# Opening the first row of both row groups with 42 of 49 source tiles at a change of step, in a graph kernel that multiplies by a matrix of edge counts

## The chip, the core and the metric

The kernel runs on one core of one Trainium2 chip (trn2). The metric is the device time of one execution in microseconds (us). The engines are named PE (TensorE matmul), PEld (TensorE weight load), DVE (VectorE), ACT (ScalarE), POOL (GpSimd) and SP (SyncE, which issues the transfers); a trailing q, as in SPq, is an engine's instruction queue.

## The reference

A graph of 6,250 nodes (padded to 49 tiles of 128) with 206,250 directed edges goes through two layers. Layer 0 gates messages by edge attributes and layer-normalises. Layer 1, where the change lies, is a five-step propagation over the same edges plus a loop on every node:

```python
deg = segment_sum(ones, col)              # degree by destination
w = rsqrt(deg)[row] * rsqrt(deg)[col]
def step(h):                              # 5 times, from h = x
    m = segment_sum(w[:, None] * h[row], col)
    return 0.2 * m + 0.8 * x              # ALPHA = 0.8
```

The last output is x plus the h of the fifth step, 48 features a node.

## The kernel before

Layer 0 fills the first 2,026 us or so and leaves in DRAM `counts_d`, a dense matrix of edge counts: 49 rows of blocks, each of 49 blocks of 128 x 128 in an 8-bit float, 784 KB a row. Layer 1 keeps the scaled node values in `acc` and, as a high and a low part in 16-bit floats, in `u_hl[:, it % 2]` (two copies, one read by this step, one written for the next). A step `it` multiplies the whole matrix by `u_hl`.

Row by row: destination row j needs 49 matmuls, one for each source tile t, which add up in one region of PSUM (`start` at t = 0, `stop` at t = 48). Rows are taken in rounds of seven (`RING = 7`, `ROUNDS = 7`), since the ring holds seven rows, and each round in two groups (`PARTS`): rows 0 to 3 go to PSUM tile `ps_u[0]`, rows 4 to 6 to `ps_u[1]`.

- **SP** (L1397, L1399) loads row n + 7 into the slot of row n once PE has raised `d_free` for row n; each slot's landing raises its own semaphore `d_in[j]`. All loads are in row order in one queue.
- **PE** (L1476 to L1492) waits at the start of a step for `d_u`, then runs the rounds; a group waits for its PSUM tile (`d_bank[k]`), a row for its load (`d_in[j]`). All in program order.
- **ACT** (L1460) copies the low halves of a finished group out of PSUM to `low_sum`.
- **DVE** (L1564 to L1574) adds the high halves (and with that gives PSUM back, `d_bank[k]`), then four more steps end in the high and low part of `u_hl` for the next step (L1572, L1574). `d_dve` counts ten of these for every round. At a step's end DVE waits for its last and raises `d_u`.

The matmul of the next step's tile t reads `u_hl` of row t. The rows of the last round of a step are rows 42 to 48; those of the rounds before are rows 0 to 41. In the first step the moving operand has 97 columns (one more sums the counts), in the other four 96.

Of the kernel before, what the change touches and what calls it, by code (L numbers as in the profile page):

```python
# [8 lines left out]
P = 128  # L9
N, H, R, G, T, E = 6250, 48, 40, 32, 119, 206250  # L10
TILES = -(-N // P)
# [39 lines left out]
RING = 7  # L51
# [7 lines left out]
def gnn_kernel(nc, x, src, dst, dist, attr, attr_t, mult_n, types, w1t, b1, w2e, emb, emb_t, adapt_t, gamma, beta,  # L59
               edge_pairs, dst_rows, dst_heads, dst_rounds, mult_rows, out):  # L60
    ctx = ExitStack()
    with ctx:
        stage = [ctx]

        def sb(name, shape, dt=F32):
            return stage[0].enter_context(nc.sbuf_tensor(name, shape, dt))

        def pb(name, shape):
            return stage[0].enter_context(nc.psum_tensor(name, shape, F32))

        def sem(name):
            return ctx.enter_context(nc.semaphore(name))

        def tiles(ap):
# [71 lines left out]
        s_mark = sem("s_mark")  # L146
# [16 lines left out]
        d_in = [sem(f"d_in{j}") for j in range(RING)]  # L163
        d_lo, d_bank = ([sem(f"d_{n}{k}") for k in range(2)] for n in ("lo", "bank"))
        d_free, d_u, d_dve, d_sq, d_ac, d_chk, d_same, d_ok = (
            sem("d_" + n) for n in ("free", "u", "dve", "sq", "ac", "chk", "same", "ok"))
# [20 lines left out]
        def either(engine, flag, if_so, if_not):  # L187
            way = engine.value_load(flag[:], min_val=0, max_val=1)  # L188
            with engine.If(way > 0):
                if_so()  # L190
            with engine.If(way < 1):
                if_not()
# [84 lines left out]
        def ids_across(pe, ps_seg, seg, ready, n, done):  # L277

            pe.wait_ge(ready, n)
            for c in range(4):  # L280
                last = nc.tensor.matmul(ps_seg[:, c, :], seg[:, c:c + 1].to_broadcast([P, P]), ident[:],
                                        start=True, stop=True)
            last.then_inc(done, 1)
# [1069 lines left out]
        with ExitStack() as st:  # L1353
# [5 lines left out]
            ring = sb("ring", [P, RING, TILES * P], F8)  # L1359
            u_hl = sb("u_hl", [P, 2, TILES, 2 * H + 2], F16)  # L1360
# [5 lines left out]
            ps_u = [pb(f"ps_u{k}", [P, 4, 2 * H + 1]) for k in range(2)]  # L1366
# [18 lines left out]
            ROUNDS = TILES // RING  # L1385
            PARTS = ((0, 4), (4, 3))
# [89 lines left out]
            @block.tensor  # L1476
            def _(pe):
                def with_matrix():
                    for it in range(STEPS):
                        pe.wait_ge(d_u, it + 1)  # L1480
                        with pe.Fori(0, ROUNDS) as r:
                            n = r + it * ROUNDS
                            for k, (j0, nj) in enumerate(PARTS):
                                pe.wait_ge(d_bank[k], n + 1)
                                for j in range(j0, j0 + nj):
                                    wide = 2 * H + (1 if it == 0 else 0)
                                    pe.wait_ge(d_in[j], n * 16 + 16)
                                    pe.sem_inc(s_mark, 1)
                                    for t in range(TILES):
                                        last = nc.tensor.matmul(ps_u[k][:, j - j0, 0:wide], ring[:, j, t * P:(t + 1) * P],  # L1490
                                                                u_hl[:, it % 2, t, 0:wide], start=(t == 0), stop=(t == TILES - 1))
                                    last.then_inc(d_free, 1)  # L1492

                def over_edges():
                    for p in range(L1PASSES):
                        with pe.Fori(0, QUADS) as q:
                            n = q + p * QUADS
                            ids_across(pe, ps_seg, seg, b_idx, n + 1, b_seg)
                            pe.wait_ge(b_eq, n + 1)
                            pe.wait_ge(b_gath[p], 64 * q + 64)  # L1500
                            for c in range(4):
                                last = nc.tensor.matmul(ps_sum[:, c, 0:H], same[:, c, :], ug[:, c, :], start=True, stop=True)
                            last.then_inc(b_sum, 1)

                with_matrix()
                pe.wait_ge(d_chk, 1)
                nc.tensor.matmul(ps_same[:], ones1[:], same_d[:], start=True, stop=True).then_inc(d_same, 1)  # L1507
                pe.wait_ge(d_ok, 1)
                either(pe, dense, lambda: pe.sem_inc(s_mark, 1), over_edges)
# [157 lines left out]
```

## Time and profile before

| | |
|---|---|
| median of 3 runs | 2611.59 us (2610.87 to 2617.03) |
| the profiled execution | 2611.02 us |
| its span, first to last instruction | 2609.3 us |
| PE busy | 2071.4 us, 79% of the span |
| matmuls of layer 1's steps (L1490) | 12005 |
| their rows in the chain that ended last | 21% of the span |

The span is what all times of rows count from. Matmuls overlap in the array: the duration of one (208 ns) is several times the distance between two starts, so the pace is to be read from counts in a stretch. A count of a stretch takes in the matmuls that are under way at its left edge.

### The profile page before, as it was taken

The page shows a single profiled execution, that of the slowest core. Times are in us where ns is not written, and L with a number is a line of the kernel's source. Part 1 is how long each engine was busy: PE and PEld are TensorE (multiplying, and loading weights), DVE is VectorE, ACT ScalarE, POOL GpSimd, SP SyncE. Part 2 cuts the span into 40 slices and gives each one's busy share as a digit, 9 for nine tenths or more (in the row PEclk, how much of TensorE's full clock was granted, in tenths as well). Part 3 has the DMA queues.
Part 4 walks back from the last instruction along what each step waited for, and adds up shares of the span by engine and source line. Part 5 has one row for each costly group of instructions (what it writes and reads, how often), then busy time and mean ns, then how long its engine had stood idle before and what let it go on. Part 6 is the DMA issues. An engine that isn't in the chain of part 4 may idle for free. (4 is left out here: it accounts for less than half of the span.)

```text
span 2609.3 us, 80300 instructions
## 1 busy us (share of the span) xinstructions
PE 2071.4 (79%) x31661; PEld 1727.2 (66%) x31661; DVE 1547.0 (59%) x3058; ACT 709.0 (27%) x1662; POOL 1138.4 (44%) x923
## 2 busy tenths in 40 slices
PE   1302699899999898989898999666662799999997
PEld 1300477676767676667676776555652799999996
DVE  4627876666666676767666776687878322222223
ACT  0204233333333333333333334333332100000000
POOL 3770277777777777877777777100000000000000
PEclk9999956555555565655656555576665899999998
DMA  7981021122121121122112221333230899999996
GB/s 231 364 170 29 9 58 58 58 58 58 58 58 57 56 59 58 58 58 59 57 57 59 58 59 58 109 109 101 85 109 34 329 361 346 341 373 347 373 348 221
DMA packets 149120, 361.96 MB, mean 139 GB/s; under 512 B 68521, under 2 KB 76553, under 8 KB 148601
## 3 DMA queue, kind: packets, MB, share of 16 engines
q1 hardware_dynamic: 119072, 312.84, 34.4%
q0 software_dynamic: 29776, 45.27, 6.8%
q8 instruction: 198, 3.24, 0.5%
q14 instruction: 74, 0.61, 0.1%
HBM read 255.83 MB, written 102.19 MB: 137 GB/s over the span
## 5 line engine op out<-in xcount | busy, mean ns | idle before, releaser
L825 POOL DMA_INDIRECT by_tile<-outrow,sidx x404 | 511.1, 1265 | 215.1 <-issue 120.4
L1490 PE MATMUL ps_u<-u_hl,ring 128*128 128x96 f16 (+1 forms) x12005 | 538.4, 208 | 71.2 <-DVEq L1551 57.3
L829 POOL DMA_INDIRECT ag<-in_attr,kept x404 | 494.9, 1225 | 212.4 <-DVE kept L1139 90.2
L1490 PEld LDWEIGHTS ps_u<-u_hl,ring 128*128 128x128 fp8e4 x12005 | 537.8, 98 | 71.8 <-issue 71.8
L874 ACT ACTIVATE full<-counts 128x392 fp8e4<-128x392 f32 x800 | 354.2, 495 | 720.0 <-PE counts L934 710.1
L934 PEld LDWEIGHTS counts<-hot_tile,hot_low 64*128 64x128 f16 x6400 | 273.9, 112 | 243.5 <-issue 120.6
L934 PE MATMUL counts<-hot_tile,hot_low 64*128 64x49 f16 x6400 | 318.6, 209 | 134.3 <-DVE hot_mult L1086 90.2
L940 PE MATMUL ps_tot<-hot_mult,hot_low 128*128 128x98 f16 x3200 | 277.1, 266 | 9.1 <-issue 9.1
L940 PEld LDWEIGHTS ps_tot<-hot_mult,hot_low 128*128 128x128 f16 x3200 | 235.1, 131 | 22.3 <-issue 10.2
L1083 DVE TENSOR_TENSOR hot_low<-cols,e_low 128x2048 f16<-128x2048 f16 x200 | 243.6, 1218 | 0.0
L1094 DVE TENSOR_TENSOR hot<-cols,place 128x4096 f16<-128x4096 f16 x101 | 230.7, 2284 | 0.0
L1086 DVE TENSOR_TENSOR hot_mult<-hot_tile,e_mult 128x784 f16<-128x784 f16 x400 | 207.2, 559 | 0.0
L1564 DVE TENSOR_TENSOR t_sb<-ps_u,low_sum 128x192 f32<-128x192 f32 x70 | 23.1, 331 | 292.3 <-ACT low_sum L1460 292.3
L1005 PE MATMUL bank_d<-attr_sb,w1s 40*48 40x512 f32 x202 | 188.1, 1032 | 0.0
L947 PE MATMUL bank_a<-facts,hot 128*128 (+1 forms) x3232 | 171.3, 172 | 1.5
L993 PEld LDWEIGHTS bank_a<-w2s,hid 49*128 49x128 f32 x808 | 143.7, 265 | 37.4 <-issue 37.4
L1125 DVE CAST sidx<-pos_f 128x4 int32<-128x4 f32 x101 | 18.3, 181 | 252.4 <-PE bank_a L947 144.9
L1460 ACT ACTIVATE low_sum<-ps_u 128x192 f32<-128x192 f32 x70 | 21.7, 310 | 531.3 <-PE ps_u L1490 531.3
L947 PEld LDWEIGHTS bank_a<-facts,hot 128*128 128x128 f16 x3232 | 140.9, 102 | 30.1 <-issue 1.9
L993 PE MATMUL bank_a<-w2s,hid 49*128 49x48 f32 x808 | 158.1, 353 | 0.9 <-ACT hid L906 0.9
L1248 POOL MEMSET zero<- 128x3200 f32 x1 | 2.8, 2764 | 340.6 <-POOLq L514 340.6
L955 PEld LDWEIGHTS bank_b<-dwin,hot_dst 128*128 128x128 bf16 x1212 | 80.6, 140 | 98.1 <-issue 95.7
(273 smaller groups left out, 2465.9 us busy)
## 6 DMA issues: line engine op xcount, KB each, us to landing
ring<-counts_d SPq DMA_DIRECT2D x245, 784.0 KB, 5.9
counts_d<-full SPq DMA_DIRECT2D x50, 784.0 KB
by_tile<-zrows SPq DMA_DIRECT2D x14, 1848.0 KB, 19.4
win<-by_tile SPq DMA_DIRECT2D x98, 264.0 KB, 2.9
ag<-in_attr,kept POOLq DMA_INDIRECT x404
by_tile<-outrow,sidx POOLq DMA_INDIRECT x404
dwin<-by_dst SPq DMA_DIRECT2D x101, 60.0 KB
by_dst<-drow SPq DMA_DIRECT2D x1, 2940.0 KB, 23.5
```

The source lines that it names most:

```text
L825: pool.indirect_dma_start(by_tile[c // 2][:, :], bass.IndirectOffsetOnAxis(ap=sidx[:, b, c:c + 1], axis=0), outrow[:, b, c, :], None).then ...
L829: pool.indirect_dma_start(ag[:, b, c, :], None, attr, bass.IndirectOffsetOnAxis(ap=kept[:, b, c:c + 1], axis=0)).then_inc(f_gath[b], 16)
L874: last = nc.scalar.activation(full[:, slot, h, :, w0:w0 + 8], counts[:, i, 0:8 * TILES].rearrange("p (w t) -> p t w", w=8), ACT.Copy, scal ...
L934: last = nc.tensor.matmul(counts[:, w // 8, (w % 8) * TILES:(w % 8 + 1) * TILES], hot_low[edges, t % 2, w // 2, :, w % 2], hot_tile[edges, ...
L940: nc.tensor.matmul(ps_tot, hot_low[:, t % 2, w // 2, :, w % 2], hot_mult[:, t % 2, w // 2, :, :, w % 2], start=False, stop=False)
L947: last = nc.tensor.matmul(ps_moved[:, c, :], hot[:, k // 2, (c % 2) * P:(c % 2 + 1) * P, k % 2], facts[:, at(q * (2 * BATCH) + k), :].rear ...
L993: last = nc.tensor.matmul(ps_gate[:, c, :], hid[:, c * P:(c + 1) * P], w2s[:], start=True, stop=True)
L1005: nc.tensor.matmul(ps_h[0:H, :], w1s[:], attr_sb[:], start=True, stop=True).then_inc(f_h, 1)
L1083: V.tensor_tensor(hot_low[:, t % 2], columns(half, P), pairs(e_low[:, bass.ds(col, WPT)], half, P), ALU.is_equal)
L1086: last = V.tensor_tensor(hot_mult[:, t % 2, :, k], hot_tile[:, t % 2], pairs(e_mult[k][:, bass.ds(col, WPT)], half, TILES), ALU.mult)
L1094: V.tensor_tensor(hot[:], columns(BATCH, ROOM), pairs(flat[:, bass.ds((i + 3) * (2 * BATCH), 2 * BATCH)], BATCH, ROOM), ALU.is_equal).then ...
L1490: last = nc.tensor.matmul(ps_u[k][:, j - j0, 0:wide], ring[:, j, t * P:(t + 1) * P], u_hl[:, it % 2, t, 0:wide], start=(t == 0), stop=(t = ...
```

## The change

PE's program for layer 1's steps is written anew; nothing else is. For the second to the fifth step the first round is taken out of the loop. At its start PE no longer waits for `d_u` but for `d_dve` to show all rounds but the last of the step before, which is rows 0 to 41 of the new `u_hl`. It then opens row 0 in `ps_u[0]` with source tiles 0 to 41, opens row 4 in `ps_u[1]` with source tiles 0 to 41, then waits for `d_u`, adds source tiles 42 to 48 to row 0, does rows 1 to 3 whole, adds tiles 42 to 48 to row 4, and does rows 5 and 6 whole. The loop runs over the other six rounds as before. The first step is as it was.

```diff
+                    def begin(it, n, k, j0):
+                        pe.wait_ge(d_bank[k], n + 1)
+                        pe.wait_ge(d_in[j0], n * 16 + 16)
+                        products(it, n, j0, j0, k, 0, TILES - RING)
+
+                    def row_group(it, n, k, j0, nj, begun):
+                        if not begun:
+                            pe.wait_ge(d_bank[k], n + 1)
+                        for j in range(j0, j0 + nj):
+                            first = TILES - RING if begun and j == j0 else 0
+                            if not first:
+                                pe.wait_ge(d_in[j], n * 16 + 16)
+                                pe.sem_inc(s_mark, 1)
+                            products(it, n, j, j0, k, first, TILES).then_inc(d_free, 1)
+
                     for it in range(STEPS):
-                        pe.wait_ge(d_u, it + 1)
-                        with pe.Fori(0, ROUNDS) as r:
-                            n = r + it * ROUNDS
+                        if it == 0:
+                            pe.wait_ge(d_u, 1)
+                        else:
+                            pe.wait_ge(d_dve, (it * ROUNDS - 1) * 10)
                             for k, (j0, nj) in enumerate(PARTS):
...
+                                begin(it, it * ROUNDS, k, j0)
+                            pe.wait_ge(d_u, it + 1)
+                            for k, (j0, nj) in enumerate(PARTS):
+                                row_group(it, it * ROUNDS, k, j0, nj, True)
+                        with pe.Fori(1 if it else 0, ROUNDS) as r:
+                            for k, (j0, nj) in enumerate(PARTS):
+                                row_group(it, r + it * ROUNDS, k, j0, nj, False)
```

`products(..., t0, t1)` is the old loop over source tiles with bounds. On PE, at the change from one step to the next, the program of before reads as follows (ps_u0 and ps_u1 are the two PSUM tiles, d_in0 to d_in6 the seven landings; the first two rows end the old step's loop):

```order
L1481 REGISTER_ALU
L1481 COMPARE_AND_BRANCH
L1481 UNCONDITIONAL_BRANCH [waits d_u]
L1481 ISA
L1487 ISA [waits d_bank0]
L1490 MATMUL ps_u0<-u_hl,ring 128x96 [waits d_in0]
L1490 MATMUL ps_u0<-u_hl,ring 128x96 x48
```

The same place on PE after the change:

```order
L1511 REGISTER_ALU
L1511 COMPARE_AND_BRANCH
L1482 MATMUL ps_u0<-u_hl,ring 128x96 [waits d_in0,d_bank0,d_dve]
L1482 MATMUL ps_u0<-u_hl,ring 128x96 x41
L1482 MATMUL ps_u1<-u_hl,ring 128x96 [waits d_in4,d_bank1]
L1482 MATMUL ps_u1<-u_hl,ring 128x96 x41
L1482 MATMUL ps_u0<-u_hl,ring 128x96 [waits d_u]
L1482 MATMUL ps_u0<-u_hl,ring 128x96 x6
L1482 MATMUL ps_u0<-u_hl,ring 128x96 [waits d_in1]
```

The wait for d_u has moved from ahead of the first matmul to behind the 84th, and a wait for the landing d_in4 now stands behind 42 matmuls where it stood behind 196. Further on in the same PE program, the new first round ends and the loop is entered:

```order
L1482 MATMUL ps_u1<-u_hl,ring 128x96 x7
L1482 MATMUL ps_u1<-u_hl,ring 128x96 [waits d_in5]
L1482 MATMUL ps_u1<-u_hl,ring 128x96 x48
L1482 MATMUL ps_u1<-u_hl,ring 128x96 [waits d_in6]
L1482 MATMUL ps_u1<-u_hl,ring 128x96 x48
L1511 UNCONDITIONAL_BRANCH
L1511 ISA
L1497 ISA [waits d_bank0]
L1482 MATMUL ps_u0<-u_hl,ring 128x96 [waits d_in0]
```

The branch into the loop stood behind the wait for d_u, in PE's pause; it now stands between two rounds of matmuls.

## Rows read from the trace of the kernel before

**Rows 1.** The page, costliest groups: busy us, mean ns | idle before.

```profile
L1490 PE MATMUL ps_u<-u_hl,ring 128*128 128x96 f16 (+1 forms) x12005 | 538.4, 208 | 71.2 <-DVEq L1551 57.3
```

**Rows 2.** Waits of PE and SP's queue, 2100 to 2600: total us, times, longest.

```profile
PE ps_u L1490 <- DVEq L1576: 14.0, 4, 3.7
...
SPq L1397 <- PE ps_u L1490: 330.5, 211, 6.6
```

**Rows 3.** Chain that ended last, the five steps' matmuls: start us, us.

```profile
2036.96 110.46 PE ps_u L1490 x2401
...
2151.11 106.77 PE ps_u L1490 x2401
...
2261.30 107.92 PE ps_u L1490 x2401
...
2372.62 106.82 PE ps_u L1490 x2401
...
2482.83 106.51 PE ps_u L1490 x2401
```

**Rows 4.** The same chain between the second and third step, and first to second.

```profile
2257.89 0.30 ACT low_sum L1460
...
2258.22 0.32 DVE t_sb L1564
...
2260.46 0.32 DVE u_hl L1574
2260.78 0.03 issue
2260.81 0.03 DVEq L1576
2260.84 0.46 issue
...
2147.87 0.16 DVE col_sum L1563
2148.03 0.23 DVE t_sb L1564
...
2150.29 0.32 DVE u_hl L1574
...
2150.67 0.44 issue
```

**Rows 5.** Stretches: length, busy us (count) by engine, PEclk, DMA share, GB/s.

```profile
core 0: us, PE busy (x) PEld busy (x) DVE busy (x) ACT busy (x) POOL busy (x), PEclk, DMA share, GB/s
2147.42:2151.11 3.69, 0.01 (x1) 0.04 (x2) 1.91 (x7) 0.29 (x1) 0.00 (x0) 0.99 0.97 377
2151.11:2154.44 3.33, 3.33 (x43) 3.33 (x44) 0.00 (x0) 0.00 (x0) 0.00 (x0) 0.50 0.28 115
2154.44:2169.46 15.02, 15.02 (x347) 15.02 (x345) 2.97 (x9) 0.62 (x2) 0.00 (x0) 1.00 0.84 286
2166.35:2256.45 90.10, 90.10 (x2063) 90.10 (x2061) 23.39 (x72) 3.73 (x12) 0.00 (x0) 1.00 0.98 374
2257.88:2261.30 3.42, 0.00 (x1) 0.03 (x2) 1.84 (x6) 0.29 (x1) 0.00 (x0) 0.85 0.96 365
2261.30:2267.08 5.78, 5.78 (x73) 5.78 (x74) 0.00 (x0) 0.00 (x0) 0.00 (x0) 0.50 0.38 122
```

**Rows 6.** Loads into slot 4 around the four step changes: issue, then landing.

```profile
L1399 SPq DMA_DIRECT2D ring<-counts_d x1: 333/333/333, 2143.2 to 2143.2; - x1
...
DMA to landing us min/median/max: 5.6/5.6/5.6
...
L1399 SPq DMA_DIRECT2D ring<-counts_d x1: 333/333/333, 2253.8 to 2253.8; - x1
...
DMA to landing us min/median/max: 5.9/5.9/5.9
...
L1399 SPq DMA_DIRECT2D ring<-counts_d x1: 333/333/333, 2365.1 to 2365.1; - x1
...
DMA to landing us min/median/max: 5.4/5.4/5.4
...
L1399 SPq DMA_DIRECT2D ring<-counts_d x1: 332/332/332, 2475.4 to 2475.4; - x1
...
DMA to landing us min/median/max: 6.5/6.5/6.5
```

**Rows 7.** The ring's loads, 42 at full pace and the first seven.

```profile
L1399 SPq DMA_DIRECT2D ring<-counts_d x42: 332/333/333, 2381.0 to 2468.9; - x42
...
DMA to landing us min/median/max: 5.4/6.0/6.7
...
L1399 SPq DMA_DIRECT2D ring<-counts_d x7: 358/443/643, 2025.9 to 2029.0; - x7
...
DMA to landing us min/median/max: 4.5/8.9/12.9
```

**Rows 8.** Transfers, 2151.1 to 2181.1: busy tenths in 40 slices, and instruction loads.

```profile
DMA  8300005599999898999969978999999999879999
...
q8 instruction: 2, 0.03, 0.5%
```

**Rows 9.** Stretches in layer 0, columns as in group 5.

```profile
1751.70:1755.10 3.40, 2.16 (x64) 1.85 (x59) 3.23 (x7) 1.19 (x3) 0.00 (x0) 1.00 0.40 142
1755.10:1758.50 3.40, 0.48 (x16) 0.48 (x16) 3.37 (x7) 0.00 (x0) 0.00 (x0) 1.00 0.54 158
```

More of the change, by code:

```diff
@@ L1478, in with_matrix, with products @@
                 def with_matrix():
+                    def products(it, n, j, j0, k, t0, t1):
+                        wide = 2 * H + (1 if it == 0 else 0)
+                        for t in range(t0, t1):
+                            last = nc.tensor.matmul(ps_u[k][:, j - j0, 0:wide], ring[:, j, t * P:(t + 1) * P],
+                                                    u_hl[:, it % 2, t, 0:wide], start=(t == 0), stop=(t == TILES - 1))
+                        return last
+                    def begin(it, n, k, j0):
+                        pe.wait_ge(d_bank[k], n + 1)
+                        pe.wait_ge(d_in[j0], n * 16 + 16)
+                        products(it, n, j0, j0, k, 0, TILES - RING)
@@ L1479, in with_matrix @@
                     for it in range(STEPS):
-                        pe.wait_ge(d_u, it + 1)
-                        with pe.Fori(0, ROUNDS) as r:
-                            n = r + it * ROUNDS
+                        if it == 0:
+                            pe.wait_ge(d_u, 1)
+                        else:
+                            pe.wait_ge(d_dve, (it * ROUNDS - 1) * 10)
                             for k, (j0, nj) in enumerate(PARTS):
[L1484 to L1492, printed above, removed]
+                                begin(it, it * ROUNDS, k, j0)
+                            pe.wait_ge(d_u, it + 1)
+                            for k, (j0, nj) in enumerate(PARTS):
+                                row_group(it, it * ROUNDS, k, j0, nj, True)
```

## The prediction

> **What bounds the kernel now.** I first asked whether layer 1's steps, about a fifth of the span, wait for PE or for the matrix rows. The waits of PE from 2100 to 2600 hold no transfer at all: PE waited four times, 14.0 us together, each time for DVE's end of a step, while SP's queue waited 330.5 us for PE to free slots [rows 2]. So PE sets the pace, and the loads run in its shadow. The chain that ended last says the same: five unbroken pieces of 2401 matmuls, with a tail of small operations between them [rows 3, 4]. A group of matmuls has a mean of 208 ns each [rows 1], but the pace is in the stretches: 90.10 us at the full clock hold 2063, of which 5 were under way at the left edge (208 ns over the pace), so 2058 in 90.10, 43.8 ns each, 2.145 us a row and 15.02 a round [rows 5].
>
> A step's piece at that pace would be 2401 x 43.8 = 105.1 us, plus 0.16 by which the last matmul outlasts one interval: 105.3. The four pieces that follow a change of step are longer, 106.77, 107.92, 106.82 and 106.51 [rows 3]. The stretches show why: after the pause the granted clock is 0.50, that is 1.2 GHz, with 43 matmuls in 3.33 us, and 73 in 5.78 us after the second pause; then 1.00 again, and at once 347 less the edge in 15.02 us, the full pace [rows 5]. So a change of step costs twice: PE's pause, and the slow start behind it.
>
> **The change part by part.** Call T the end of a step's last matmul: 2147.42, 2257.88, 2369.22, 2479.44 (start plus length) [rows 3].
>
> *The pause.* From T to the next piece's start: 3.69, 3.42, 3.40 and 3.39, sum 13.9 us [rows 3]. Without a pause the next matmul starts 0.04 behind the last start and not behind its end, 0.16 each, 0.65 more. The most that can go is 14.55 us.
>
> *The slow start.* 106.77 + 107.92 + 106.82 + 106.51 = 428.0, less 4 x 105.3 = 421.2: 6.8 us [rows 3, 5]. If PE doesn't pause, the clock has no reason in this trace to fall: from 2166.35 to 2256.45 it is 1.00 throughout, and the low grants of this stage follow the pauses [rows 5]. I count all 6.8. The Trainium skill, "TensorE: Matmul & The Clock Gate", "What's actually happening", says that the throttled state is the default and that activity releases it; the trace agrees. The same page says that for modelling the ramp's cost is under 1% of a typical span and not to be fitted closely; by that the term would be left out and the gain be 14.55 less the wait below. It is small here too, 0.26% of the span, yet a third of the gain, so I follow the rows.
>
> *What now fills the pause.* The openings are no extra matmuls, only 84 of the same, 84 x 0.0438 = 3.68 us of work from T - 0.12 to T + 3.56. The wait for `d_u` behind them: DVE's last operation ended at T + 2.90 at the second change (2260.46 + 0.32) and at T + 3.19 at the first, and PE's first matmul came 0.46 and 0.44 us after DVE's queue was through, at T + 3.42 and T + 3.69 [rows 4]. Those 0.45 us contained the loop's entry, which is now elsewhere, so the true answer lies between T + 3.0 and T + 3.42, in time for T + 3.56; after the first step, with its additional sum, between 3.25 and 3.69. Cost 0 to 0.13, taken as 0.
>
> *The bank.* Opening row 4 needs DVE to have read `ps_u[1]`: 2258.22 + 0.32, T + 0.7, at the first change 2148.26, T + 0.8 [rows 4]. PE gets there at T + 1.72 (42 matmuls of 0.0438 from T - 0.12). Free.
>
> *Row 4's load.* This is the new wait. Slot 4 is refilled when the old row 4 (row 46) ends, about 4.1 us before T, and PE now wants it at T + 1.72 and not behind four rows. The four loads were issued at 2143.2, 2253.8, 2365.1 and 2475.4 and took 5.6, 5.9, 5.4 and 6.5 [rows 6]: landed at T + 1.4, 1.8, 1.3 and 2.5. To that comes the time from the signal to the matmul, 0 to 0.46 by [rows 4]; that PE's queue was refilled in time at all other rows lets me take 0.2. The waits are then 0, 0.3, 0 and 1.0, sum 1.3 us. Behind that wait in PE's program stand rows 0 to 3, though their loads are in, so it is time lost on the path. Bounds: all four loads as fast as 5.4 [rows 7] cost 0; all four as slow as 6.7 with 0.46 cost (6.7 - 4.1 + 0.46 - 1.72) = 1.3 each, 5.4 us. Nothing before T is changed, so the four loads should be nearly what they were.
>
> *Slots freed later.* Row 0 now ends at T + 3.9, its slot is wanted again a round later at T + 14.9: 11 us for a load of 6.0. Row 4's slot keeps a round's 13. Free. ACT and DVE get their first group at T + 10.3, when DVE has long been idle.
>
> *Code.* PE's program grows by a round of some 690 instructions (343 matmuls with as many weight loads) for each of four steps. In the two rounds after a change two pieces of code were loaded, 0.5% of 16 engines in 30 us, so about 1.2 us each [rows 8], and from 2154.44 on both rounds ran at the full pace [rows 5]. The load is hidden behind code already there. Taken as 0. The loop's entry, now between rounds, is like the loop's return, which the 90.10 us contain six times without a visible gap [rows 5].
>
> Sum: 14.55 + 6.8 - 1.3 = 20.05. The profiled execution took 2611.02, so 2591.0. The median shown, 2611.59, lies 0.6 above it, within the runs' scatter; I give 2591.2.
>
> **Rivals.**
>
> *The short wait costs the clock (0.06).* If 1 us at row 4's load is enough for a low grant, the 6.8 us stay: 2598. Against it: in layer 0, PE was busy for only 2.16 of 3.40 us and the clock was still 1.00 in the stretch after [rows 9]; a pause of 1.0 us leaves PE busier than that.
>
> *The loop's entry stalls for code (0.08).* If the branch from the new round into the loop, in mid flow, waits for a piece of code, it costs one load of 1.2 us [rows 8] at each of four places, 4.8 us: 2596. It decides if the loop's start isn't among the instructions already there. For it speaks only that this code has never been entered without a pause ahead; against it the full pace of the loop's returns. The Trainium skill, "Runtime: NRT & Kernel Launch", "Instruction fetch mechanics", states that a taken branch whose target is outside the current two pages (of 256 instructions each) forces a fetch before execution goes on. A round here is longer than two such pages, and its returns show no stall, so the trace does not agree as far as it goes; hence the small chance.
>
> *The transfers become the bound (0.05).* At PE's full pace the DMA engines are 0.98 busy at 374 GB/s [rows 5], and after each pause they had idle slices in which the ring was full [rows 8]. If they need those breaks, PE's gain comes back as waits for `d_in`, and the time stays near 2611. Against it: 42 loads in a row at full pace took 5.4 to 6.7 us without PE waiting once [rows 2, 7], and the first seven, issued from 2025.9 to 2029.0, landed from 2030.4 to 2041.9, 1.92 us a row, where PE needs 2.145 [rows 7].
>
> *Slower: row 4's load is far too late (0.03).* PE is stuck in front of row 4 with rows 0 to 3 loaded. At a load time of L the wait is L - 4.1 + 0.2 - 1.7. With the 12.9 us that the seventh load of the burst took [rows 7] it is 7.3, four times 29 us, against 21.35 gained: 2619. It decides from 5.3 us a wait, L = 10.9. That needs a queue several rows deep; at T only two or three rows are outstanding.
>
> **How the numbers follow.** The forecast has a chance of 0.78; alone it would lie between 2589 (no wait for row 4, and half a us of scatter) and 2595.5 (5.4 us of waits). The range takes in both milder rivals, the clock and the code: 2589.0 to 2598.5, and leaves out the bound by transfers, the slower case and a little scatter. What a measurement can tell from no change is about 0.3%, 7.8 us. All of the first three cases gain more, 0.92; within 0.3% are the transfers, 0.05; slower is the last, 0.03.
>
> **What the changed profile would show.** Four step changes where the chain goes from matmul to matmul, with at most about 1 us of idle PE, released by the ring's load and placed behind 42 matmuls, and no wait for DVE's end of step. A granted clock of 1.00 from the first step's start to the end of the fifth. From the end of one step's last matmul to the next, 105.1 us and the short wait, where there were 110 to 111. If I am wrong it will be by idle time ahead of the 43rd matmul (the load, with the clock's grant telling whether it cost more), ahead of the 85th (`d_u`), or at the loop's entry 343 matmuls in (code), or by single waits for loads in every round (transfers).

## The result and the profile after

The changed kernel takes 2592.17 us (median of 6 runs, 2588.25 to 2598.74) against 2612.93 for the kernel before (6 runs, 2610.11 to 2617.03). The ratio is 0.9923, 95% interval 0.9909 to 0.9938; of 2612.93 that is 20.1 us less, between 16.2 and 23.8. The profiled execution took 2590.87 us, its span is 2589.1.

The page's row of the steps' matmuls, and PE's waits from 2036 to 2570 (line waited for, total us, times, longest), against [rows 1, 2]:

```profile
L1482 PE MATMUL ps_u<-u_hl,ring 128*128 128x96 f16 (+1 forms) x12005 | 531.6, 206 | 61.1 <-DVEq L1572 57.2
...
PE ps_u L1482 <- issue: 3.2, 7, 1.1
PE ps_u L1482 <- DMA ring<-counts_d: 0.7, 1, 0.7
```

The four waits for DVE's end of step, 14.0 us, are gone. One wait for the ring's load has come, and seven that the profile puts down to nothing it shows ("issue"). The stretches of the four steps that the change touches, columns as in [rows 5]:

```profile
2143.58:2249.09 105.51, 105.32 (x2406) 105.19 (x2404) 27.35 (x85) 4.37 (x14) 0.00 (x0) 1.00 0.98 372
2249.09:2358.19 109.10, 105.92 (x2406) 105.32 (x2404) 27.30 (x84) 4.36 (x14) 0.00 (x0) 1.00 0.97 362
2358.19:2463.46 105.27, 105.24 (x2406) 105.12 (x2403) 27.30 (x84) 4.37 (x14) 0.00 (x0) 1.00 0.98 375
2463.46:2569.00 105.54, 105.27 (x2405) 105.16 (x2402) 27.29 (x84) 4.36 (x14) 0.00 (x0) 1.00 0.88 338
```

The clock is at its upper level, 2.4 GHz, throughout these four steps. Three steps are within 0.5 us of the 105.1 us that 2401 matmuls need at the full pace; the third step of the five lost 4 us more. The chain that ended last shows where (start us, us, what):

```profile
2245.20 6.41 DMA ring<-counts_d
2251.60 0.14 issue
2251.74 17.07 PE ps_u L1482 x386
2268.80 0.65 issue
2269.45 5.69 PE ps_u L1482 x126
2275.14 0.46 issue
2275.59 5.72 PE ps_u L1482 x127
2281.31 1.09 issue
2282.41 0.38 PE ps_u L1482 x5
2282.78 0.32 issue
2283.10 77.08 PE ps_u L1482 x1757
```

The first two pieces are the wait for row 4's load. The load was issued at 2245.20, landed 6.41 us later, and PE went on 0.14 us after that, behind its 42nd matmul. The other four stand behind the 428th, 554th, 681st and 686th matmul of the step, three of them in the middle of a row, where the program waits for nothing, and the last, close behind another, at the loop's first return. The first three lie 126 and 127 matmuls apart, some 254 instructions of PE, two for each matmul. Below, such an idle time of PE is a **code stall**, and a **piece** of code is one 16 KB packet on the queue that the profile lists as `q8 instruction`; the experiments show that the two belong together.

For all that follows, the **stage** is layer 1's 12005 matmuls, from the first start to the last end. Before, it runs from 2036.96 to 2589.33, 552.4 us. After:

```profile
L1482 PE MATMUL ps_u<-u_hl,ring x12005: 202/207/285, 2033.7 to 2569.0; 128*128 128x96 f16 x157, 128*128 128x97 f16 x40
```

Starts run from 2033.7 to 2569.0, with 0.2 for the last matmul 535.5 us: the stage gained 16.9 us. The other 3.3 us between the two profiles are in layer 0, which the change doesn't touch: layer 1's first matmul came at 2037.0 before and at 2033.7 after. In all twelve profiles of this study it lies between 2030.8 and 2043.2. A stall below is given from start to start of two matmuls, less the pace of 0.044; that is 0.16 more than the idle time in a row.

### The profile page after: what moved, and what is told of

It is laid out like the page before. It is cut to its first block and busy times, and to the rows that moved or that the text cites. A ratio compares the mean times of both kernels' runs of the same rounds, so it can differ in the third digit from the quotient of the medians.

```text
span 2589.1 us, 80284 instructions
## 1 busy us (share of the span) xinstructions
PE 2060.1 (80%) x31661; PEld 1712.0 (66%) x31661; DVE 1547.8 (60%) x3058; ACT 709.9 (27%) x1662; POOL 1142.8 (44%) x923
## 5 line engine op out<-in xcount | busy, mean ns | idle before, releaser
L829 POOL DMA_INDIRECT ag<-in_attr,kept x404 | 501.6, 1242 | 212.5 <-DVE kept L1139 90.4
L1482 PE MATMUL ps_u<-u_hl,ring 128*128 128x96 f16 (+1 forms) x12005 | 531.6, 206 | 61.1 <-DVEq L1572 57.2
L1482 PEld LDWEIGHTS ps_u<-u_hl,ring 128*128 128x128 fp8e4 x12005 | 530.4, 98 | 62.2 <-issue 62.1
L940 PEld LDWEIGHTS ps_tot<-hot_mult,hot_low 128*128 128x128 f16 x3200 | 232.4, 130 | 22.2 <-issue 10.5
```

Of the source, the lines that this page charges most:

```text
L829: pool.indirect_dma_start(ag[:, b, c, :], None, attr, bass.IndirectOffsetOnAxis(ap=kept[:, b, c:c + 1], axis=0)).then_inc(f_gath[b], 16)
L940: nc.tensor.matmul(ps_tot, hot_low[:, t % 2, w // 2, :, w % 2], hot_mult[:, t % 2, w // 2, :, :, w % 2], start=False, stop=False)
```

## The experiments

**The written-out round without the openings.** The changed kernel without `begin`:

```diff
-                            pe.wait_ge(d_dve, (it * ROUNDS - 1) * 10)
-                            for k, (j0, nj) in enumerate(PARTS):
-                                begin(it, it * ROUNDS, k, j0)
...
-                                row_group(it, it * ROUNDS, k, j0, nj, True)
+                                row_group(it, it * ROUNDS, k, j0, nj, False)
```

> Edit: nothing is opened ahead; PE waits for d_u at the start of a step as before the change, but the first round of steps 2 to 5 stays written out ahead of the loop. So it has the changed kernel's code and the old pauses. By stage I mean layer 1's 12005 matmuls, first start to last end: 552.4 us before, 535.5 after the change. Theory, the stalls of 0.4 to 1.3 us without a releaser in the changed kernel are PE waiting for its own instructions, which it runs through in a straight line for two rounds: some stalls stay here, fewer, since the pause and the slow start give the loading a lead; stage 552.4 to 556, and five instruction loads a step where there were three. Rival, the stalls come from the opened rows or from the ring's transfers at full pace: none here, stage 552.4.

The stage took 550.3 us. PE in the third step, from its first matmul on (start, us, how many, idle before):

```profile
2266.19 24.37 PE L1482 MATMUL ps_u<-u_hl,ring 128*128 128x96 f16 x553 [3.11 <-DVEq L1594]
2291.90 7.29 PE L1482 MATMUL ps_u<-u_hl,ring 128*128 128x96 f16 x162 [1.34 <-issue]
```

A stall of 1.5 us behind the 553rd matmul with nothing opened ahead: the openings are not its cause. In steps 2 to 5 the stalls sum to 2.0 us, and each step loads its code in 5 or 6 pieces, as in the changed kernel, where the kernel before loads 2 or 3. The stage is shorter than I had it because one slow start is missing, which takes some 2.5 us off, and because the pauses are shorter: 13.4 us together, less the pace, against 14.6 before. The loop's entry no longer stands in them. Ahead of these two full-length pauses the work was the same, yet the first left the clock at 1.00 and the second was followed by 0.50 within the stretch:

```profile
2262.90:2266.19 3.29, 0.18 (x5) 0.06 (x2) 1.84 (x6) 0.29 (x1) 0.00 (x0) 1.00 0.98 364
2266.19:2281.20 15.01, 15.01 (x343) 15.01 (x344) 2.05 (x6) 0.33 (x1) 0.00 (x0) 1.00 0.86 289
2372.80:2376.13 3.33, 0.21 (x5) 0.09 (x3) 1.84 (x6) 0.29 (x1) 0.00 (x0) 1.00 0.97 369
2376.13:2391.14 15.01, 15.01 (x308) 15.01 (x309) 2.05 (x6) 0.33 (x1) 0.00 (x0) 0.89 0.74 256
```

**The changed kernel with light loads.** From the second step on a load brings 4 blocks of 49, and the other 45 of a slot keep what they held, so this kernel doesn't compute the reference's steps 2 to 5:

```diff
-                            sp.dma_start(ring[:, j, :].bitcast(U8), counts_d[at].rearrange("b p c -> p (b c)")).then_inc(d_in[j], 16)
+                            w = TILES * P if it == 0 else 4 * P
+                            sp.dma_start(ring[:, j, 0:w].bitcast(U8), counts_d[at, :, 0:w].rearrange("b p c -> p (b c)")).then_inc(d_in[j], 16)
```

> Edit of the changed kernel: from the second step on, each load into the ring brings 4 of a row's 49 blocks, and the rest of the slot keeps old rows, so the product of steps 2 to 5 is another one; number and order of loads, waits and matmuls are the same. It takes away 92% of the ring's traffic in steps 2 to 5. If the stalls in mid row are instruction loads held up by the ring's traffic: none in steps 2 to 5, no wait for row 4 either, stage 531.3. If instructions arrive too slowly at full pace whatever else moves: stalls stay, stage 534 to 535.

The stage took 531.8 us. Steps 2 to 5:

```profile
2151.50:2256.59 105.09, 105.09 (x2405) 105.09 (x2403) 27.32 (x85) 4.35 (x14) 0.00 (x0) 1.00 0.13 31
2256.59:2361.71 105.12, 105.12 (x2406) 105.12 (x2404) 27.25 (x84) 4.34 (x14) 0.00 (x0) 1.00 0.13 32
2361.71:2466.79 105.08, 105.08 (x2405) 105.08 (x2403) 27.25 (x84) 4.35 (x14) 0.00 (x0) 1.00 0.13 31
2466.79:2571.86 105.07, 105.07 (x2404) 105.07 (x2402) 27.25 (x84) 4.34 (x14) 0.00 (x0) 1.00 0.11 28
```

Each of these steps is at the pace of PE, without one stall, with the same program of PE and as many pieces of code. Here is the traffic of the first 35 us of the third step, in the changed kernel and then here (packets, MB, share of 16 engines):

```profile
q1 hardware_dynamic: 2219, 12.34, 94.1%
q8 instruction: 5, 0.08, 0.9%
```

```profile
q1 hardware_dynamic: 2304, 1.05, 12.4%
q8 instruction: 6, 0.10, 1.2%
```

So PE can run through new code at full pace; it stalls when the code's loads have to share the DMA engines with the ring's. The pieces show in what way. The first 24 us of the second step, in the changed kernel and then here:

```profile
q8 instruction: 3, 0.05, 0.7%
```

```profile
q8 instruction: 4, 0.07, 1.3%
```

A piece is not moved more slowly beside the ring's data: its packet took 0.9 to 1.1 us in steps 2 to 5 of the changed kernel and 0.9 to 1.4 here. It begins later. In that second step the pieces ended 6.5, 13.2, 19.7 and 25.6 us behind the step's first matmul in the changed kernel and 5.7, 11.3, 17.0 and 22.2 here. PE uses up 256 instructions in 5.6 us. The light loads keep up with that; beside the full ring a piece came every 6.3 us (median of steps 2 to 5; 5.6 here), and PE caught up with them behind the 609th matmul. In the first step, whose loads are whole in this kernel too, one stall of 0.5 us stood behind the 321st matmul.

**Two rounds written out.** One more straight round ahead of the loop:

```diff
+                            for k, (j0, nj) in enumerate(PARTS):
+                                row_group(it, 1 + it * ROUNDS, k, j0, nj, False)
-                        with pe.Fori(1 if it else 0, ROUNDS) as r:
+                        with pe.Fori(2 if it else 0, ROUNDS) as r:
```

> Edit of the changed kernel: two rounds are written out ahead of the loop instead of one, the loop runs over the other five. A third straight round of new code at full pace. Theory (PE outruns the loading of its code): 7 or 8 loads of code a step, and stalls in the third round too; their sum in steps 2 to 5 at least 1.5 times the 4.0 us of the changed kernel, stage 537 to 542. Rival (the stalls belong to the entry into the loop alone): one stall more or less, stage 535.5.

The stage took 540.8 us. PE in its second step:

```profile
2140.42 27.31 PE L1482 MATMUL ps_u<-u_hl,ring 128*128 128x97 f16 x616
2168.10 5.63 PE L1482 MATMUL ps_u<-u_hl,ring 128*128 128x96 f16 x125 [0.37 <-issue]
2174.80 5.74 PE L1482 MATMUL ps_u<-u_hl,ring 128*128 128x96 f16 x127 [1.07 <-issue]
2181.36 5.69 PE L1482 MATMUL ps_u<-u_hl,ring 128*128 128x96 f16 x126 [0.81 <-issue]
2187.23 2.95 PE L1482 MATMUL ps_u<-u_hl,ring 128*128 128x96 f16 x64 [0.18 <-issue]
```

In this step, once the first stall has come, one follows every 125 to 127 matmuls to the end of the loop's first turn; in the third and fourth it is three in a row at that distance. The code stalls of steps 2 to 5 sum to 8.6 us against 4.0 in the changed kernel, 2.2 times for one and a half times the new code. The stalls are not a matter of the loop's entry: one alone, of 0.3 us in the fifth step, stands at the entry itself, two matmuls behind another.

**One body, only row 0 opened.** The written-out round goes back into the loop, whose body (PE of the kernel before, with `d_dve` waited for ahead of the loop) reads

```diff
+                                for j in range(opened):
+                                    pe.wait_ge(d_in[j], n * 16 + 16)
+                                    pe.sem_inc(s_mark, 1)
+                                    products(it, j, j0, k, 0, TILES - RING)
+                                if opened:
+                                    pe.wait_ge(d_u, it + 1)
```

> Edit: the first round is not written out; the loop over all seven rounds has one body that opens row 0 with 42 tiles, then waits for d_u, then finishes row 0. Row 4 isn't opened. Code as long as before the change. The 42 matmuls cover 1.84 us of PE's pause, so about 1.5 us of pause are left at each of four changes. If a pause of 1.5 us leaves the clock at full: stage 530.9 + 6 = 537. If it costs the clock as the long pause did: 537 + 6.9 = 544. Theory of instruction loads: no stalls in mid row, three loads a step. Rival (stalls from openings or transfers at full pace): stalls of some 4 us in all, stage 541.

The stage took 536.3 us, so one of the two openings gives nearly as much as both. The third step's start:

```profile
2252.83 3.08 PE L1482 MATMUL ps_u<-u_hl,ring 128*128 128x96 f16 x67
2257.10 1.09 PE L1482 MATMUL ps_u<-u_hl,ring 128*128 128x96 f16 x21 [1.19 <-DVEq L1591]
```

```profile
2253.90:2257.10 3.20, 2.01 (x47) 1.86 (x44) 1.84 (x6) 0.29 (x1) 0.00 (x0) 1.00 0.99 372
2257.10:2272.10 15.00, 15.00 (x343) 15.00 (x344) 2.97 (x9) 0.62 (x2) 0.00 (x0) 1.00 0.95 340
```

The four pauses (1.7, 1.4, 1.4 and 1.4 us from start to start) left the clock at 1.00, and of code stalls there were 0.4 us in steps 2 to 5, 0.3 of them at the loop's first return in the fifth step, though the code is no longer than before the change.

**One body, both rows opened, groups of 3 and 4 rows.** The body of the next kernel, with this line besides:

```diff
-            PARTS = ((0, 4), (4, 3))
+            PARTS = ((0, 3), (3, 4))
```

> Edit: the loop over seven rounds has one body that opens the first row of both groups and then waits for d_u, nothing is written out twice, and the groups are rows 0 to 2 and 3 to 6 (PARTS = ((0, 3), (3, 4))), so that the second opened row's slot is refilled one row earlier, 6.3 us ahead of the end of a step. Theory (instruction loads, and row 4's load): both losses of the changed kernel go, the second row's load lands about at the end of the step, 1.7 us before it is wanted; DVE's last group is 4 rows wide, 0.3 us longer, so d_u may cost 0.1 a step. Stage 530.9 to 531.5, against 535.5 changed; time about 2612 - 21 = 2590 to 2591, 4 below the changed kernel on like terms. Rival (stalls from transfers at full pace): stage 535 or more.

The expectation failed. The stage took 537.3 us, and the time was 2599.68 us (6 runs) against 2614.68 (11 runs), ratio 0.9945, interval 0.9928 to 0.9962. PE in the third step:

```profile
2250.80 18.15 PE L1482 MATMUL ps_u<-u_hl,ring 128*128 128x96 f16 x405
2269.42 1.77 PE L1482 MATMUL ps_u<-u_hl,ring 128*128 128x96 f16 x37 [0.47 <-issue]
```

The wait stands behind the opening of row 0 not only at a step's start but in any round: 17 of them, up to 0.9 us and 6.5 us together. One code stall of 0.6 us came in the fourth step. Row 3, the second opened, has seven matmuls left when its turn comes and is finished 0.3 us behind row 2, so two slots come free almost together and the second load queues behind the first. All loads from 2050 to 2560:

```profile
DMA to landing us min/median/max: 4.9/6.8/8.9
```

In the changed kernel that median is 6.0. By slots, the loads into slots 0 to 2 have medians of 6.0 to 6.3 here, those into slot 3 of 7.4, between 6.2 and 8.3. The queue doesn't recover at once: slots 4 to 6 have 7.6, 7.4 and 7.2. My 1.7 us of slack were worked out with a load of 6; at 7.4 half a us is left, at 8.3 none.

**One body, both rows opened, groups as in the change.** `row_in(j, n)` waits for the landing of row j:

```diff
+                            for k, (j0, nj) in enumerate(PARTS):
+                                pe.wait_ge(d_bank[k], n + 1)
+                                row_in(j0, n)
+                                products(it, j0, j0, k, 0, TILES - RING)
+                            pe.wait_ge(d_u, it + 1)
+                            for k, (j0, nj) in enumerate(PARTS):
+                                for j in range(j0, j0 + nj):
+                                    if j > j0:
+                                        row_in(j, n)
+                                    products(it, j, j0, k, TILES - RING if j == j0 else 0, TILES).then_inc(d_free, 1)
```

> Edit: the loop with one body of uniform34, but with the groups of the changed kernel, rows 0 to 3 and 4 to 6, so that in each of the 35 rounds row 4 is opened behind row 0. The wait for row 4's load, four times in the changed kernel, now comes in every round. Rows 3 and 4 are finished 0.3 us apart, so their loads queue behind each other, as in uniform34 where the second took 7.4 to 7.8 us: the wait is 7.6 - 4.1 + 0.2 - 1.7, about 2.0 us a round, 68 us over 34 rounds; by the changed kernel's own load time of 5.9 it would be 0.3 a round, 10 us. Stage 595 by the first, 541 by the second. Pauses of 1.4 to 1.7 us left the clock at full in uniform1; if 2.0 us every 15 us cost it here, 10 us or more on top.

The stage took 588.8 us, nearer to the first of the two figures, 595, than to 541:

```profile
PE ps_u L1482 <- issue: 47.5, 34, 3.0
```

34 waits of 1.4 us of idle time on average, with a median of 6.9 us for the loads into slot 4, not the 7.6 of the expectation. So the wait for row 4 is real. In the change, where the openings come once in seven rounds, slot 4's load at a change of step is issued 2.1 us behind that of slot 3, and the wait is smaller; here it follows 0.7 us behind. Three of these pauses were followed by a grant of 0.50, at 2064.4, 2549.1 and 2600.3.

**One body, rows 0 and 1 opened on three PSUM tiles.** PE of the kernel above, with the opening loop over the first two groups, and

```diff
-            PARTS = ((0, 4), (4, 3))
+            PARTS = ((0, 1), (1, 3), (4, 3))
```

ACT and DVE are changed too: they take three groups a round, and the semaphores between them and PE count 3 groups and 15 operations a round instead of 2 and 10.

> Edit: the loop over seven rounds has one body, written once, that opens row 0 and row 1 with 42 tiles each and then waits for d_u. Each opened row needs a PSUM tile of its own, so the groups are row 0, rows 1 to 3 and rows 4 to 6, on three PSUM tiles; DVE and ACT do three groups a round instead of two. Row 1's slot is refilled 10.7 us ahead of the end of a step, so even a load of 8.9 us is there in time. Theory (the changed kernel still loses to row 4's load and to its own code's loading): code is no longer than before the change, both losses go, up to 1 us of stalls may stay since three loads of code a step are left; stage (first matmul start to last end of layer 1) 530.9 to 532, against 535.5 changed and 552.4 before; time about 21 us below before. Rival (what stays is owed to PE at full pace against the ring's transfers): stage 535 or more, as in uniform34.

The stage took 533.0 us, 1.0 more than I allowed and 2.5 less than the changed kernel's. No step waits behind its 42nd or 84th matmul; what is left are stalls of the code's kind, 2.5 us, for instance in the fourth step:

```profile
2363.83 13.82 PE L1482 MATMUL ps_u<-u_hl,ring 128*128 128x96 f16 x309
2378.78 1.38 PE L1482 MATMUL ps_u<-u_hl,ring 128*128 128x96 f16 x28 [1.12 <-issue]
```

So three pieces of code a step are enough to stall PE when no pause stands ahead of them. The time was 2592.26 us (6 runs, 2587.07 to 2604.66) against 2610.36 (11 runs), ratio 0.9934, interval 0.9913 to 0.9955.

**The same kernels once more.**

> Edit: none, the changed kernel once more, to see how far its stalls and layer 0's length scatter. If the stalls depend on where the code's loads meet the ring's: other sizes at about the same matmuls (42, 553, 609, 681 of a step), sum 3 to 6 us, stage 534 to 538. Time before minus 17 to 20 us. Layer 1's first matmul started at 2037.0, 2033.7, 2042.8, 2037.6, 2040.3 and 2034.4 in the six profiles so far, so it may lie anywhere from 2033 to 2043.

Stage 535.5 us again: 0.8 us of waits behind the 42nd matmul, 2.9 of code stalls in steps 2 to 5, and 0.5 in the first step. The stalls stood behind five of the same six matmuls (428, 571, 609, 681 and 686, not 554), with other sizes. Time 2594.10 us (6 runs), on the same chip as the kernel on three PSUM tiles, ratio 0.9934, interval 0.9919 to 0.9948.

> Edit: none, three_groups once more. If its 533.0 us of stage, 2.5 less than the changed kernel's 535.5 in two profiles, is more than chance, the stage is again between 531.5 and 534, with at most 3 us of stalls and none at the 43rd or 85th matmul of a step.

Stage 532.6 us, stalls 2.8, none behind the 42nd or 84th matmul. The stage on three PSUM tiles is shorter in two profiles of two; the time of the whole kernel can't tell it from the changed kernel's (0.9934 both).

> Edit: none, the kernel before once more, for the scatter of what the change takes away. The four pauses should be 3.4 to 3.9 us again (start to start), as in unrolled_only. Whether each is followed by a slow start is not sure any more: in unrolled_only the second of four pauses of 3.3 us was not. Stage (first matmul start to last end of layer 1) 550 to 553; the changed kernel's 535.5 was the same in two profiles.

Stage 552.6 us; pauses of 3.9, 3.6, 3.6 and 3.6 us from start to start, and all four slow starts were there.

| kernel | stage, us | waits or pauses behind the 42nd matmul, steps 2 to 5 | code stalls, steps 2 to 5 |
|---|---|---|---|
| before (two profiles) | 552.4, 552.6 | none (pause ahead of the first) | 0, 0 |
| changed (two profiles) | 535.5, 535.5 | 1.1, 0.8 | 4.0, 2.9 |
| written-out round alone | 550.3 | none (pause ahead of the first) | 2.0 |
| light loads | 531.8 | 0 | 0 |
| two rounds out | 540.8 | 1.8 | 8.6 |
| one body, row 0 | 536.3 | 5.7 | 0.4 |
| three groups (two profiles) | 533.0, 532.6 | 0 | 2.5, 2.8 |

That the changed kernel's stage was 535.5 us twice is chance. The first step begins at the low grant in every profile, and its length hangs on when the grant rises: at 2036.9 in the first profile of the changed kernel, at 2041.6 in the second. Steps 2 to 5 alone took 425.6 and 424.3 us after the change, and with their pauses 442.1 and 443.1 before: 16.5 and 18.8 us less.

## Why the prediction came out as it did

The forecast was 2591.2, the measurement 2592.17, inside the range; not every term of the sum held.

**The pause: right.** It was priced at 14.55 us. All four went, and the openings covered them to the last: PE never waited for `d_u`, also after the first step, where I had left 0 to 0.13 open, and the bank cost nothing.

**The slow start: right here, less certain than put.** The 6.8 us went and the clock stayed at 1.00 in steps 2 to 5. The table of pauses now is: of twelve full pauses at a change of step (two profiles of before, the written-out round alone) eleven were followed by a slow start. The term is worth its full amount only in the runs in which all four come.

**Row 4's load: right.** Named with its place, 1.3 us with bounds of 0 to 5.4; measured 1.1 and 0.8. The experiment with the same groups and openings in every round showed that it grows to 1.4 us on average, up to 3.0, when two slots come free together.

**Code: the step that failed.** The prediction said "The load is hidden behind code already there. Taken as 0." It cost 4.0 and 2.9 us in steps 2 to 5, and 0.4 and 0.5 in the first. I had read its cover off two rounds that followed a pause and a slow start, which give the loads of code time that the change takes away; that they do was not measured alone, and with the pauses back (the written-out round alone) the stalls were 2.0 us, not zero. The rival had code stalls at the loop's entry, 4.8 us, with a chance of 0.08. The sum came near, the place did not: no stall stood at an entry; they stand in the straight run, in steady distances once they have begun. The rule of the Trainium skill that I named with it ("Runtime: NRT & Kernel Launch", "Instruction fetch mechanics") ties the stall to a taken branch; in the changed kernel's trace the four entries and all but one of the returns in steps 2 to 5 are free, and straight code stalls. In all the profiles together, steps 2 to 5 have six stalls of 0.1 to 0.5 us at the loop's entry or first return, each 2 to 15 matmuls behind another stall, so a branch may add to a stall that has just been; that was not measured alone. What decides it was shown by taking the ring's traffic away (share 0.98 to 0.13): no stall at all. That it takes both, the new code at full pace and the ring at full traffic, is shown by the light loads on one side and the loop's later turns, which have the traffic and ran at 15.02 us, on the other. The loss lies in when a piece's packet begins, not in how long it takes; what holds its beginning back was not resolved.

**The sum against the time.** By its terms the stage should have fallen from 552.4 to 532.3; it fell to 535.5, a gain of 16.9 (17.1 in the second pair of profiles) for the 20.05 forecast; without the first step it is 16.5 and 18.8. The ratio gives 20.1 with an interval that reaches down to 16.2, and the second measurement gave 17.2 (13.6 to 21.1). So the closeness of 2592.17 to 2591.2 owes something to luck, layer 0's scatter; by its mechanism the forecast was 1 to 4 us too good.

**The picture of the changed profile.** It had at most about 1 us of idle PE at a change of step, released by the ring's load behind 42 matmuls. That came, but most of PE's idle time stood elsewhere, in mid row, at none of the places named for being wrong. The picture also had a clock of 1.00 from the first step's start, which no profile shows:

```profile
2033.67:2036.90 3.23, 3.23 (x41) 3.23 (x42) 0.00 (x0) 0.00 (x0) 0.00 (x0) 0.50 1.01 421
```

The kernel before starts its first step in the same way (0.50 to 2041.8), so the sum doesn't hang on it.

**The rivals.** The clock didn't fall in the short waits, and the kernel that opens only row 0 shows that even pauses of 1.4 to 1.7 us, four of four, leave it alone, while with both rows opened in every round it fell 3 times in 34 pauses. The transfers didn't become the bound: on three PSUM tiles PE keeps the full pace from the second round of each step on with all loads whole. The slower case didn't come near: with 6.4 us the latest of the four loads was far from 10.9.

## What to carry to other kernels

Work that needs only what is ready can be put into the pause between dependent phases, and it is worth more than the pause if the clock falls in it; covering part of a pause (42 of 84 matmuls here) already kept the clock and gave nearly the whole gain (16.1 us of stage against 16.9, in one profile). Put the early work into the loop's body where that costs nothing, rather than writing a round out: PE's own instructions come through the same DMA engines as its data, and the same code without a pause ahead can stall where it didn't behind one. Where a row is wanted earlier than before, look up when its slot comes free and whether two slots now come free together, for the second load then took over 1 us longer than the one ahead of it (medians of 7.4 against 6.3 us and of 6.9 against 5.5 in the two kernels in which this came every round).

## What the hardware showed that was not expected

A full pause of 3.3 us ahead of a step left the granted clock at 1.00 once in twelve; what preceded it on the engine was the same each time, the end of a step. PE's stalls on code show as "issue", idle time without a releaser, in the middle of a row. In the changed kernel the piece loaded ahead of the stall that ended at 2269.45 lies in the stretch 2267.1 to 2268.1, with 5.9% of 16 engines in 1.0 us, 0.94 us of one engine:

```profile
q8 instruction: 1, 0.02, 5.9%
```

PE went on 1.4 us after its end, and 1.3 to 1.5 us after the end of such a load at the other stalls in mid row; at the loop's return it was 2.2.
